# First directed step ordered matrix by matrix over four graphs, with the first matrix loaded and split in three pieces

## What was changed

In the first step all four graphs are projected by matrix 0, then by matrix 1, then by matrix 2. Matrix 0 is loaded and split in three pieces of 192 KB, one for each chunk of features, and TensorE waits for each piece by itself. Each matrix has its own bias transfer behind it, and matrix 0 of layer 1 is loaded ahead of gamma and beta. GpSimd waits for gamma and beta later. The lists of TensorE, ScalarE and VectorE for this step are written out anew; all later steps keep their order, but for one split of layer 1 on ScalarE. Cut to its core:

```diff
+def proj_nth(t, g, m):
+
+    return m * GROUP + g if t == 0 else (t * GROUP + g) * MATS + m
...
+            def load_first_bias(m):
+                sp.dma_start(d_bias[:, 0, m, :], directed_bias[0, m].partition_broadcast(P)).then_inc(first_bias_in[m], 16)
+
+            for g in (0, 1):
+                sp.dma_start(features[:, g:g + 1, :], graphs_of(x, g, 1)).then_inc(x_in[g], 16)
+            for c in range(CHUNKS):
+                sp.dma_start(raw[:, first_chunk(c)], weights[:, first_chunk(c)]).then_inc(first_raw_in[c], 16)
+            load_first_bias(0)
+            for g in (2, 3):
+                sp.dma_start(features[:, g:g + 1, :], graphs_of(x, g, 1)).then_inc(x_in[g], 16)
+            for m in range(1, MATS):
+                load_weights(0, (m,))
+                load_first_bias(m)
             sp.dma_start(features[:, GROUP:GRAPHS, :], graphs_of(x, GROUP, GROUP)).then_inc(x_later_in, 16)
             sp.dma_start(adj_t[:, :, :], graphs_of(adj, 0, GRAPHS)).then_inc(adj_in, 16)
+            load_weights(1, (0,))
             sp.dma_start(d_gamma[:, :, :], directed_gamma.partition_broadcast(P)).then_inc(first_params_in, 16)
             sp.dma_start(d_beta[:, :, :], directed_beta.partition_broadcast(P)).then_inc(first_params_in, 16)
-            sp.dma_start(d_bias[:, 1:DIRECTED, :, :], directed_bias[1:DIRECTED].partition_broadcast(P)).then_inc(params_in, 16)
-            load_weights(1)
+            load_weights(1, range(1, MATS))
+            sp.dma_start(d_bias[:, 1:DIRECTED, :, :], directed_bias[1:DIRECTED].partition_broadcast(P)).then_inc(later_bias_in, 16)
             sp.dma_start(adjT_t[:, :, :], graphs_of(adjT, 0, GRAPHS)).then_inc(adjT_in, 16)
             sp.dma_start(b_bias[:, :, :], bilinear_bias.partition_broadcast(P)).then_inc(params_in, 16)
...
+            def wait_first_chunk(c):
+                if c < CHUNKS - 1:
+                    pe.wait_ge(first_low_done, c + 1)
+                else:
+                    pe.wait_ge(split_done, 1)
+
             def project(t, g, matrices=range(MATS)):
                 pe.wait_ge(hT_ready, nth(t, g))
                 for m in matrices:
-                    if t or g:
-                        pe.wait_ge(proj_ready, (t * GROUP + g - 1) * MATS + m + 1)
-                    if g == 0:
+                    n = proj_nth(t, g, m)
+                    if n >= MATS:
+
+                        pe.wait_ge(proj_ready, n - MATS + 1)
+                    if g == 0 and n:
                         wait_weights(t, m)
                     for c in range(CHUNKS):
-                        last = product(pe, w_bank[m][:, 0:FEATS], hT_of(t, c, g), [part[:, m, c, :] for part in w_of(t)],
+                        if n == 0:
+                            wait_first_chunk(c)
+                        last = product(pe, w_bank[n % MATS][:, 0:FEATS], hT_of(t, c, g), [part[:, m, c, :] for part in w_of(t)],
                                        start=(c == 0), stop=(c == CHUNKS - 1))
                     last.then_inc(proj_in_psum, 1)
...
+            def first_projections():
+                for g in range(GROUP):
+                    transpose_h(0, g)
+                    project(0, g, matrices=(0,))
+                high_scores(0, 0)
+                project(0, 0, matrices=(1,))
+                high_scores(0, 1)
+                project(0, 1, matrices=(1,))
+                project(0, 2, matrices=(1,))
+                add_cross(0)
+                project(0, 3, matrices=(1,))
+                project(0, 0, matrices=(2,))
+                project(0, 1, matrices=(2,))
+                transpose_d_delta(0)
+                project(0, 2, matrices=(2,))
+                transpose_h(1, 0)
+                transpose_h(1, 1)
+                project(0, 3, matrices=(2,))
+
             def directed(t):
...
                 pe.matmul(dT_bank[:, 0:NODES], ident[:, :], ident[:, :], start=True, stop=True)
-            transpose_h(0, 0)
-            transpose_h(0, 1)
-            project(0, 0)
-            transpose_h(0, 2)
...
+                take_high(t // HALVES + 1, (2,) if t % HALVES else (0,))
                 take_hT_high(t + 1, 0)
                 take_hT_high(t + 1, 1)
                 if fresh(t + 1):
                     pre_norm(t + 1, (2, 3))
+                if t % HALVES == 0:
+                    take_high(t // HALVES + 1, (1,))
                 if kind(t + 1) == "D":
                     if has_residual(t):
                         d_norm(t, 0)
...
+            def take_first_high(c):
+                at = first_chunk(c)
+                act.wait_ge(first_raw_in[c], 16)
+                act.activation(w_parts[0][0][:, at], raw[:, at], ACT.Copy)\
+                   .then_inc(first_high_done if c < CHUNKS - 1 else high_done, 1)
+
+            take_first_high(0)
+            take_first_high(1)
             take_hT_high(0, 0)
+            take_first_high(2)
+            take_hT_high(0, 1)
+            take_hT_high(0, 2)
             take_high(0, (1,))
-            take_hT_high(0, 1)
+            take_hT_high(0, 3)
             take_high(0, (2,))
-            take_hT_high(0, 2)
-            take_hT_high(0, 3)
             for t in range(STEPS):
                 if kind(t) == "D":
...
-                    dve.tensor_tensor(proj[:, g, m, :], w_bank[m][:, 0:FEATS], d_bias[:, t // HALVES, m, :], ALU.add)\
+                    n = proj_nth(t, g, m)
+                    if t == 0 and g == 0:
+                        dve.wait_ge(first_bias_in[m], 16)
+                    if t == HALVES and g == 0:
+                        dve.wait_ge(later_bias_in, 16)
+                    dve.wait_ge(proj_in_psum, n + 1)
+                    dve.tensor_tensor(proj[:, g, m, :], w_bank[n % MATS][:, 0:FEATS], d_bias[:, t // HALVES, m, :], ALU.add)\
                        .then_inc(proj_ready, 1)
 
             def add_scores(t):
...
+            def first_step():
+                take_projection(0, 0, matrices=(0,))
+                pre_norm_stats(0, 1)
+                first_norm(1)
+                take_projection(0, 1, matrices=(0,))
+                take_hT_low(0, 2)
+                take_projection(0, 2, matrices=(0,))
+                split_low(0, 1)
+                take_hT_low(0, 3)
+                take_projection(0, 3, matrices=(0,))
+                take_projection(0, 0, matrices=(1,))
+                split_low(0, 2)
+                take_projection(0, 1, matrices=(1,))
+                take_projection(0, 2, matrices=(1,))
+                pre_norm_stats(1, 0)
+                add_scores(0)
+                take_projection(0, 3, matrices=(1,))
+                take_projection(0, 0, matrices=(2,))
+                pre_shift_of(1, 0)
+                mask_scores(0)
+                take_projection(0, 1, matrices=(2,))
+                pre_norm_stats(1, 1)
+                dve.wait_ge(built, 9)
+                mask_transposed(0)
+                take_projection(0, 2, matrices=(2,))
+                take_hT_low(1, 0)
+                take_hT_low(1, 1)
+                split_low(1, 0)
+                find_scales(0)
+                take_projection(0, 3, matrices=(2,))
+                pre_shift_of(1, 1)
+
             def directed(t):
...
+            def split_first_low(c):
+                at = first_chunk(c)
+                if c < CHUNKS - 1:
+                    dve.wait_ge(first_high_done, c + 1)
+                else:
+                    dve.wait_ge(high_done, 1)
+                dve.tensor_tensor(w_parts[0][1][:, at], raw[:, at], w_parts[0][0][:, at].bitcast(F32), ALU.subtract)\
+                   .then_inc(first_low_done if c < CHUNKS - 1 else split_done, 1)
+
             pre_norm_stats(0, 0)
             first_norm(0)
-            split_low(0, 0)
+            split_first_low(0)
+            split_first_low(1)
             take_hT_low(0, 0)
-            pre_norm_stats(0, 1)
-            split_low(0, 1)
+            split_first_low(2)
             take_hT_low(0, 1)
-            split_low(0, 2)
-            first_norm(1)
-            dve.wait_ge(first_bias_in, 16)
-            take_projection(0, 0)
-            take_hT_low(0, 2)
-            take_hT_low(0, 3)
-
-            dve.wait_ge(h_ready[0], GROUP)
...
+                if t == 0:
+                    pool.wait_ge(first_params_in, FIRST_PARAMS)
...
             pool.wait_ge(built, 11)
-            pool.wait_ge(first_params_in, FIRST_PARAMS)
```

More of the change, by code:

```diff
@@ L187, in build @@
         x_in = [sem(f"x_in_{g}") for g in range(GROUP)]
-        x_later_in, adj_in, adjT_in, first_bias_in, first_params_in, params_in = (
-            sem("x_later_in"), sem("adj_in"), sem("adjT_in"), sem("first_bias_in"), sem("first_params_in"), sem("params_in"))
+        x_later_in, adj_in, adjT_in, first_params_in, params_in = (
+            sem("x_later_in"), sem("adj_in"), sem("adjT_in"), sem("first_params_in"), sem("params_in"))
+        later_bias_in = sem("later_bias_in")
+        first_bias_in = [sem(f"first_bias_in_{m}") for m in range(MATS)]
```

(91 more changed lines are left out.)

## The program it belongs to

```python
h = jnp.maximum(_layernorm(x, axis=-1), 0.0)            # x: 64 graphs x 128 nodes x 384
x = x + _L0_gnn_ref(h, adj, W_left, b_left, W_self, b_self, W_right, b_right, gamma, beta)
...                                                     # L1 (two directed layers), L2 (two bilinear), L3 (attention)

def _L0_gnn_ref(...):                                   # the first directed layer
    u = jnp.einsum('bld,bmd->blm', h, h) / jnp.sqrt(d)
    delta = jax.nn.softmax(u, axis=-1) * adjacency
    attn = delta / (jnp.sum(delta, axis=2, keepdims=True) + 1e-10)
    h_left = h @ W_left.T + b_left                      # matrix 0
    h_self = h @ W_self.T + b_self                      # matrix 1
    h_right = h @ W_right.T + b_right                   # matrix 2
    ctx = upper(attn) @ h_left + diag(attn) * h_self + lower(attn) @ h_right
    return jax.nn.relu(_layernorm(ctx) * gamma + beta)
```

## The kernel as it stood

| | before |
|---|---|
| median of 3 runs (lowest to highest) | 417.28 us (416.67 to 419.68) |
| time of the profiled execution | 417.26 us |
| its span on the slowest core (all cores) | 415.5 us (411.9 to 415.5) |
| PE busy | 386.1 us (93%) |
| DVE busy | 318.2 us (77%) |

### One profiled run, no edit

The page is one execution under the profiler, slowest core; times in us unless marked ns, Lnnn a source line. Parts: engine busy times, 40 slices in busy tenths (PEclk is TensorE's granted clock), DMA queues, the critical chain, the costliest instruction groups (busy, mean ns, idle before and its releaser), DMA issues.

```text
span 415.5 us, 6563 instructions; the slowest of 8 cores (411.9 to 415.5 us)
## 1 busy us (share of the span) xinstructions
PE 386.1 (93%) x2264; PEld 339.2 (82%) x2264; DVE 318.2 (77%) x1014; ACT 163.2 (39%) x367; POOL 116.3 (28%) x167
## 2 busy tenths in 40 slices
PE   5899999989899999998999979999958999999995
PEld 5798798878798798895897877897856878889885
DVE  2868989779979878899586895865998983557673
ACT  2334262433130141334426424214406377557660
POOL 2201762871300202924910080000170180000000
PEclk9699999998999999999999998999997999999995
DMA  7999601001101001101000031000000000000101
GB/s 180 299 270 223 156 1 59 1 2 57 58 2 57 0 2 58 57 2 58 0 2 0 3 114 58 0 0 2 1 0 2 0 2 1 21 21 21 38 21 38
DMA packets 9040, 19.55 MB, mean 47 GB/s; under 512 B 1584, under 2 KB 5808, under 8 KB 8880
## 3 DMA queue, kind: packets, MB, share of 16 engines
q1 hardware_dynamic: 9008, 19.14, 16.2%
HBM read 17.57 MB, written 1.57 MB: 46 GB/s over the span
## 4 chain that ended last, share of the span: by engine, by line
PE 61%; DVE 25%; POOL 4%; issue 3%; ACT 3%; DMA 2%; SPq 1%; DVEq 0%; POOLq 0%
PE bank L109 14%; PE bank L110 14%; PE bank L111 14%; PE bank L571 4%; PE bank L556 3%; DVE features L847 3%; PE bank L543 3%; DMA raw_weights<-in_weights 2%; DVE weights_low L939 2%; DVE hT L839 2%; DVE proj L854 2%; PE bank L324 2%; DVE stats L908 2%; DVE h L902 2%; PE bank L467 2%
## 5 line engine op out<-in xcount | busy, mean ns | idle before, releaser
L109 PE MATMUL bank<-weights_high,hT 128*128 128x384 f32 x288 | 103.1, 358 | 10.4 <-DVE value L1016 5.2
L110 PE MATMUL bank<-weights_low,hT 128*128 128x384 f32 x288 | 99.1, 344 | 0.0
L111 PE MATMUL bank<-weights_high,hT 128*128 128x384 f32 x288 | 99.1, 344 | 0.0
L109 PEld LDWEIGHTS bank<-weights_high,hT 128*128 128x128 f32 x288 | 56.2, 195 | 13.6 <-DVE hT L839 5.7
L110 PEld LDWEIGHTS bank<-weights_low,hT 128*128 128x128 f32 x288 | 56.3, 196 | 0.5
L111 PEld LDWEIGHTS bank<-weights_high,hT 128*128 128x128 f32 x288 | 56.1, 195 | 0.0
L854 DVE TENSOR_TENSOR proj<-bank,directed_bias 128x384 f32<-128x384 f32 x72 | 39.2, 552 | 14.7 <-PE bank L111 14.6
L639 ACT ACTIVATE hT<-bank 128x384 fp32r<-128x384 f32 x48 | 21.6, 487 | 59.2 <-PE bank L324 59.1
L109 PE MATMUL bank<-hT,weights_high 128*128 128x512 f32 x108 | 44.1, 408 | 0.2 <-DVE hT L839 0.2
L110 PE MATMUL bank<-hT,weights_high 128*128 128x512 f32 x108 | 42.1, 390 | 0.0
L111 PE MATMUL bank<-hT,weights_low 128*128 128x512 f32 x108 | 42.1, 390 | 0.0
(11 more groups left out here) (123 smaller groups left out, 793.5 us busy)
## 6 DMA issues: line engine op xcount, KB each, us to landing
raw_weights<-in_weights SPq DMA_DIRECT2D x18, 576.0 KB, 3.9
out<-features SPq DMA_DIRECT2D x8, 192.0 KB, 1.9
directed_bias<-in_directed_bias SPq DMA_DIRECT2D x1, 1152.0 KB, 16.3
features<-in_x SPq DMA_DIRECT2D x4, 192.0 KB, 5.3
features<-in_x SPq DMA_DIRECT2D x1, 768.0 KB, 13.3
directed_bias<-in_directed_bias SPq DMA_DIRECT2D x1, 576.0 KB, 12.4
directed_gamma<-in_directed_gamma SPq DMA_DIRECT2D x1, 576.0 KB, 15.7
directed_beta<-in_directed_beta SPq DMA_DIRECT2D x1, 576.0 KB, 13.8
```

The source lines that it names most:

```text
L109: pe.matmul(out, left[0], right[0], start=start, stop=False)
L110: pe.matmul(out, left[0], right[1], start=False, stop=False)
L111: return pe.matmul(out, left[1], right[0], start=False, stop=stop)
```

## Timing with the edit

Slower: a run takes 1.2% more time than it did.

The changed kernel is slower: 422.49 us against 417.28 us, both the median of 5 runs measured side by side (the figures given above for the kernel before are of these 5), a ratio of 1.0116 with a 95% interval of 1.0081 to 1.0150.

The account below looks back on a forecast made before the run. TensorE was taken to bound this part. A first projection 3 us earlier, mostly lost again before graphs 2 and 3, left a gain of 0.6 us: 417.3 - 0.6 = 416.7 us, range 413.0 to 419.8 us.

Parts of the forecast that it names:

- the first projection would start near 9.2 us, 3 us earlier: TensorE's first projection, by matrix 0 in pieces: start near 9.2 us instead of 12.16, with only the last third split after 9.09.
- this start would not be kept: First step: most of the 3 us is lost again, as preparation of graphs 2 and 3 loses covering matmuls; 0.6 us stays.
- VectorE would begin the statistics of graphs 2 and 3 near 11.2 us: VectorE's list, first step: these statistics start only after graph 0's result is taken, near 11.2 us, and take 1.01 us.
- graph 2 would start near 15.6 and graph 3 near 19.7 us, 0.6 us ahead of the old kernel: Projections by matrix 0: graph 2 near 15.6 us, graph 3 near 19.7 against the old kernel's 20.32 at that point.
- the other side would be at 419.5 us, through the clock: Strongest slower case: clock stays at 0.50, some eighteen matmuls take 0.32 instead of 0.17 us, chain longer; no separate chance given.
- the third split, moved later, would fit beside TensorE: VectorE carries the third split, 1.36 us, into later time, where it still has idle time beside TensorE.

## Looking back

### Why the prediction was wrong

The main cause of the slower kernel is the order of the instruction lists in the first step, not the order by matrices as such. Every graph's preparation stands behind the projection of the graph before, so TensorE waits three times inside the projections by matrix 0 (1.17, 1.17 and 2.05 us on the slowest core). With those lists reordered and all else of the change kept, the kernel took 416.5 us where the changed one took 422.5 and the old one 417.3 to 418.0 in its three sets of runs. About half of the loss reaches the time through the clock: with the waits filled by useless multiplications, the granted clock stayed at 1.00 on all cores from 8 to 32 us and the changed kernel took 419.6 us. The prediction had summed to 416.7 us, 0.6 under the old kernel, with nothing in that sum for a wait before graph 1 or for matmuls at half clock.

- **That the first projection would start near 9.2 us, 3 us earlier.** Right: 8.8 to 9.9 us over the cores, against 11.0 to 12.5 before (on the slowest core of each 9.9 against 12.2).
- **That this start would not be kept.** Right in direction, and right in its mechanism for graph 2 (statistics behind a result) and graph 3 (behind the 1.35 us split of matrix 1). With the pieces put into the old kernel alone, the start came at 8.65 us, a wait of 4.28 us for matrix 1 followed, and the time was that of before (ratio 1.0005).
- **That VectorE would begin the statistics of graphs 2 and 3 near 11.2 us.** This is the step that failed. It began them at 12.5 to 14.6 us. The prediction let them follow graph 0's result and put nothing for the low half of graph 1, which VectorE's list has ahead of that result. That half needs graph 1's transposes; the old list of TensorE had them ahead of graph 0's projection, the new one has them behind it. So VectorE stood idle for 2.3 to 3.9 us over the eight cores, with that half, graph 0's result and then the statistics next in its list, and TensorE waited 1.17 us before graph 1, a wait that the prediction lacks. With the preparation moved forward the statistics started at 9.8 to 11.0 us. This is in step with the Trainium skill, "PSUM — Partial Sum Buffer", section "Engine vs sequencer instructions", which says that VectorE's queue is strictly first in, first out.
- **That graph 2 would start near 15.6 and graph 3 near 19.7 us, 0.6 us ahead of the old kernel.** Following from it: 17.1 to 19.2 and 22.0 to 24.2 us. On the slowest core the same amount of work was done at 23.45 in place of 20.32 us, 3.1 us behind. By the first convolution it was 4.8 us behind (42.71 against 37.92), and the half clock from 24.4 to 27.8 us alone is worth 1.7 by an estimate, half of these 3.4 us. By the second pair of scores in the next step it was 5.5 us behind (57.29 against 51.82).
- **That the other side would be at 419.5 us, through the clock.** The mechanism was real, but it was left out of the sum, and the term was too small: it charged eighteen slower matmuls and hardly any longer chain. The clock fell on every core between 16 and 28 us, after windows of 4.00 us in which TensorE was busy for 1.56 to 2.90 us, and filling the waits gave back 2.8 us. The Trainium skill, "TensorE: Matmul & The Clock Gate", section "HAM oscillation — how this bites in real kernels", describes a kernel in which the wait for a transfer after each short burst of matmuls sets the clock back, so that the next burst runs slow. The waits drawn there are of about 3 to 5 us. The pattern is the same here, with 0.57 of full clock from 24 to 28 us, but the last two waits before that were of 1.17 and 2.05 us only. With the waits filled in both kernels and the clock at full, 2.5 us remain between them: ratios to the old kernel as it was of 1.0049 for the changed and 0.9988 for the old one. (The 2.8 and the 2.5 add up to 0.5 more than the 4.8 of the ratio; that is what the filling gave the old kernel, and its interval, 0.9969 to 1.0007, includes no gain.)
- **That the third split, moved later, would fit beside TensorE.** It did; no wait of TensorE for that split shows in the trace. A smaller loss was not foreseen: from the first convolution to the second scores of the next step, 14.6 us pass on the slowest core against 13.9 before, with a new wait of 0.6 us, and it stands in all variants of the new order that were run. Its cause was not tested. In the trace, VectorE has no idle time from the convolution to those scores, and a weight split of 1.35 us starts behind the first convolution (at 43.15 us) that the old kernel had done ahead of it (at 36.27), while two low halves (1.01 us) moved the other way.

What stays open: how the loss splits between clock and chain run by run, since one leads to the other, and why the features of graphs 2 and 3 land 1 to 2.5 us later on one core than on the rest, a core that was the latest in the profiled execution of the variant at 416.5 us. Nor was the order by graphs run with preparation as early, so what the order by matrices costs or gains by itself stays open.

### What to carry to other kernels

When a loop is turned round so that every item needs its first operand at once, walk each engine's list and ask for every wait what stands behind it: preparation that was covered by work on the first item loses its cover. Put preparation ahead of the taking of results, and count a wait twice, once for itself and once for the clock that it may cost after. On several cores the latest one sets the time, so a variant is judged by its latest core: with only graph 1's transposes moved ahead, the second scores of the next step started 1.5 us sooner in the median core and 0.4 in the latest, and the time stayed at 422.1 us.

### What the runs showed of the hardware

The clock can fall while TensorE is fully busy: on the slowest core of the changed kernel it was 1.00 from 18 to 24 us, where TensorE was busy for 2.77 of 6.00 us, and 0.50 from 24.4 to 27.8 us, where it was busy throughout.

```profile
core 1: us, PE busy (x) PEld busy (x) DVE busy (x) ACT busy (x) POOL busy (x), PEclk, DMA share, GB/s
...
18.00:24.00 6.00, 2.77 (x16) 2.44 (x16) 3.16 (x5) 3.08 (x4) 0.04 (x1) 1.00 1.02 273
24.40:27.80 3.40, 3.40 (x15) 3.40 (x14) 0.56 (x1) 0.53 (x2) 0.00 (x0) 0.50 0.82 222
```

The last wait ended at 23.45 us, so the fall came 0.9 us after it and lasted 3.4 us; a reader who looks for the cost in the wait doesn't find it. With the statistics and transposes of graphs 2 and 3 moved forward, seven cores were busy for 2.0 to 3.2 us of the window from 12 to 16 us and kept 1.00 from 16 us on; the eighth was busy for 1.29 us and ran the next window at 0.50. The busy time of such a window doesn't tell alone what follows: in the changed kernel five cores were busy for 2.0 to 2.4 us of the same window, at a clock of 1.00, and ran the next one at 0.68 to 0.76.
